# A pipelined attention and FP4 block: 26 of 33 steps taken out of an engine loop and written out with constants

### What is the reference?

```python
def fp4_quant_dequant(x):            # blocks of 16 along the last dimension
    xb = x.reshape(shape[:-1] + (shape[-1] // BLOCK, BLOCK))
    scale = jnp.maximum(jnp.max(jnp.abs(xb), axis=-1, keepdims=True) / 6.0, 1e-12)
    xn = xb / scale
    q = _GRID[jnp.searchsorted(_MID, jnp.abs(xn))] * jnp.sign(xn) * scale
    return q.reshape(shape)
...
q, k, v = x @ Wq + bq, x @ Wk + bk, x @ Wv + bv     # 16 heads of 64
scores = einsum('bhlm', q, k) / 8
out = einsum('blhd', scores, v) @ Wo + bo
...
x = x + attn(layernorm(x))
g = layernorm(x)
h = silu(fp4_linear(g, w_gate)) * fp4_linear(g, w_up)
x = x + fp4_linear(h, w_down)
```

### What does the change do?

The loop is gone. The function `pipeline` calls the body with a Python integer for each of the 33 steps, on SyncE, GpSimd, ScalarE, VectorE and TensorE. All waits compare with constants and all addresses are constants. The order of the work on each engine, its buffers and its semaphores are the same. `DEPTH` is renamed `LAG`, which keeps its value of 4 in the one place where it is still used.

```diff
-    DEPTH = 4
+    LAG = 4
...
         def pipeline(eng, body):
 
-            for i in range(DEPTH):
-                body(i, i % 2)
-            with eng.Fori(DEPTH, NB - 2, 2) as i:
-                body(i, 0)
-                body(i + 1, 1)
-            for i in range(NB - 2, NB + 1):
+            for i in range(NB + 1):
                 body(i, i % 2)
...
             def step(i, s):
-                b = i - DEPTH
+                b = i - LAG
```

### What does the profiler show before the change?

How to read it: one execution, slowest core, us unless ns; L and a number is a source line. 1 busy time by engine, 2 the same in 40 slices (tenths; PEclk the granted TensorE clock), 3 DMA queues, 4 the chain that set the end, 5 groups by cost and what they waited for, 6 DMA issues and landing times.

```text
span 409.0 us, 9190 instructions
## 1 busy us (share of the span) xinstructions
PE 393.0 (96%) x2818; PEld 364.1 (89%) x2818; DVE 355.8 (87%) x969; ACT 242.2 (59%) x569; POOL 115.3 (28%) x271
## 2 busy tenths in 40 slices
PE   4999999999999999999999999999999999999856
PEld 3888899999999999999999999999999999999745
DVE  6477898989898889998988998989888999898996
ACT  4656665666556656665565566655655666556342
POOL 4034122333332223333322233333222333331100
PEclk9999999999999999999999999999999999999998
DMA  8940000000000000000000000000000000000000
GB/s 222 315 136 0 2 2 14 15 13 13 13 13 13 5 8 13 13 13 13 13 13 12 1 13 13 13 13 13 13 13 0 13 13 13 13 13 14 14 15 26
DMA packets 11358, 11.19 MB, mean 27 GB/s; under 512 B 761, under 2 KB 10962, under 8 KB 11346
## 3 DMA queue, kind: packets, MB, share of 16 engines
q1 hardware_dynamic: 11346, 11.04, 9.0%
HBM read 6.84 MB, written 4.19 MB: 27 GB/s over the span
## 4 chain that ended last, share of the span: by engine, by line
PE 89%; DVE 5%; POOL 1%; DMA 1%; ACT 1%; issue 1%; SPq 0%; POOLq 0%
PE ps_m L842 27%; PE ps_h L892 9%; PE ps_gb L828 7%; PE ps_gb L831 7%; PE ps_gb L827 7%; PE ps_h L884 5%; PE ps_x L777 3%; PE ps_m L811 3%; PE ps_up L875 2%; PE ps_up L872 2%; PE ps_gate L872 2%; PE ps_up L871 2%; PE ps_gate L875 2%; PE ps_gate L871 2%; PE ps_x L852 2%; PE ps_x L775 2%
## 5 line engine op out<-in xcount | busy, mean ns | idle before, releaser
L370 ACT COPY GB<-ps_gb 128x512 f32<-128x512 f32 x128 | 75.1, 587 | 102.1 <-PE ps_gb L831 101.7
L842 PE MATMUL ps_m<-GB,A_T 128*128 128x128 f32 x1024 | 135.3, 276 | 0.1
L842 PEld LDWEIGHTS ps_m<-GB,A_T 128*128 128x128 f32 x1024 | 127.5, 191 | 7.0 <-ACT GB L370 5.4
L295 POOL TENSOR_TENSOR var<-mv,eps 128x2 f32<-128x2 f32 x64 | 28.0, 438 | 262.5 <-DVE mv L462 262.5
L827 PE MATMUL ps_gb<-B_hi,G_hi 128*128 128x512 f32 x128 | 61.0, 477 | 0.0
L831 PE MATMUL ps_gb<-B_hi,G_lo 128*128 128x512 f32 x128 | 50.9, 398 | 0.0
L828 PE MATMUL ps_gb<-B_lo,G_hi 128*128 128x512 f32 x128 | 50.9, 397 | 0.0
L892 PE MATMUL ps_h<-wd_T,hz_T 128*128 128x128 f32 x372 | 48.1, 280 | 1.2 <-ACT hz_T L388 1.2
L892 PEld LDWEIGHTS ps_h<-wd_T,hz_T 128*128 128x128 f32 x372 | 45.2, 196 | 1.7 <-ACT hz_T L388 1.7
L298 POOL TENSOR_TENSOR rstd<-var,half 128x2 f32<-128x2 f32 x64 | 44.6, 697 | 5.0
L544 DVE TENSOR_TENSOR h<-ps_up,silu 128x352 f32<-128x352 f32 x62 | 32.5, 524 | 15.0 <-ACT silu L404 14.3
(11 more groups left out here) (149 smaller groups left out, 765.6 us busy)
## 6 DMA issues: line engine op xcount, KB each, us to landing
out_dram<-x_all SPq DMA_DIRECT2D x31, 128.0 KB, 1.7
x_all<-in_L_attn_x_dram SPq DMA_DIRECT2D x1, 3840.0 KB, 16.4
wq_in<-in_L_attn_Wq_dram SPq DMA_DIRECT2D x1, 512.0 KB, 3.7
wk_in<-in_L_attn_Wk_dram SPq DMA_DIRECT2D x1, 512.0 KB, 4.7
wv_in<-in_L_attn_Wv_dram SPq DMA_DIRECT2D x1, 512.0 KB, 6.9
wo_in<-in_L_attn_Wo_dram SPq DMA_DIRECT2D x2, 256.0 KB, 7.7
x_all<-in_L_attn_x_dram SPq DMA_DIRECT2D x2, 128.0 KB, 5.8
ffn_in<-in_L_ffn_w_down_dram SPq DMA_DIRECT2D x1, 176.0 KB, 6.8
```

The costliest lines, as they stand in the source:

```text
L370: nc.scalar.copy(GB[:, c, :], ps_gb[c % 2][:, :]).then_inc(s_gbs, 1)
L842: mm = nc.tensor.matmul(ps_m[:, M_], A_T[:, 4 * c + k, :], GB[:, c, k * D:(k + 1) * D], start=first, stop=last)
```

### What were the times without the change?

| what | value |
|---|---|
| time, median of 3 | 412.27 us |
| span of the profiled execution | 409.0 us |
| PE busy | 393.0 us, 96%, x2818 |
| PEld (weight loads) busy | 364.1 us, 89%, x2818 |
| DVE (VectorE) busy | 355.8 us, 87%, x969 |
| ACT (ScalarE) busy | 242.2 us, 59%, x569 |
| POOL (GpSimd) busy | 115.3 us, 28%, x271 |
| chain that ended last | PE 89%, DVE 5% |
| instruction fetch seen in the trace | 12 packets, 0.15 MB |

### What was predicted before the run?

The prediction took TensorE to bound all 26 changed steps, busy 302.88 of 302.88 us. It added 26 x 0.06 = 1.6 us to 412.27 us, giving 413.9 us, with a range of 412.2 to 415.4 us.

### What happened to the run time?

The kernel needs nearly the same time, 0.44% more.

The kernel with all steps written out takes 414.05 us, against 412.24 us for the kernel before in the same comparison (20 runs each): a ratio of 1.0044, 95% interval 1.0028 to 1.0060. It is slower by 1.8 us, a little over 0.4%. The prediction was 413.9 us.

What follows compares the result with a forecast made beforehand.

Steps and rivals of the forecast that it cites:

- TensorE bounds the steps, and the loop costs it nothing: Steps 4 to 30: TensorE busy 302.88 of 302.88 us, no hole at a loop turn, so removing branch and register arithmetic gains nothing.
- The steps already written out show what the others will cost: Step 30, with constants, takes 11.71 us, 0.06 us over a loop step; all 26 steps take that over, 1.6 us.
- VectorE's saved 0.25 us: Hole ahead of the output's addition, once in two steps; VectorE is busy 273.29 of 302.88 us, so its saving is lost.
- Nothing else moves: Outside the 26 steps: step 4 and the steps before it, and the drain, stay as they are.
- room for the fetch of a longer program: The longer program must be fetched; no row shows that cost, so a little room was left above the forecast.
- The term of 1.6 us: Wait ahead of the first weight load of the sum into ps_m: 26 x 0.06 = 1.6 us added.
- The rival named: 0.06 us belongs to the loop's ends, turns hide about 0.1 us; 13 turns return 1.3 us: 411.0 us; faster by over 0.2%: 0.08.
- steps 2 and 3 of the kernel before run on without holes: Straight code ahead of the loop: said to show no holes beyond the wait ahead of the sum's first weight load.

### Why was the prediction right?

The prediction said 413.9 us, slower by 1.6 us; measured were 414.05 us against 412.24 us, slower by 1.8 us (ratio 1.0044, interval 1.0028 to 1.0060).

**The main cause.** In the written-out program, the wait that is met last ahead of the sum into ps_m, the one for ScalarE's copy of GB, stands on a wait instruction of its own in front of TensorE's weight load. The load then starts 0.11 us after the copy's end instead of 0.05 us. TensorE has no slack (busy for 302.88 of 302.88 us over these steps), so every step lasts 11.71 us instead of 11.65 us; over the 26 steps that left the loop the two traces differ by 304.54 - 302.89 = 1.65 us. Putting the wait on a separate instruction in the looping kernel, with nothing written out, also gave steps of 11.71 us and 1.25 us more time (interval 0 to 1.9 us). Two written-out programs with the wait on the matmul, one by swapping two lines, one by moving the other wait elsewhere, both had steps of 11.65 us. On one chip, the change took 416.71 us and these two 414.86 and 414.76 us, so the wait's place was worth 1.85 to 1.95 us of time; their traces differ by 1.84 us over 30 steps. So it is the place of the late wait and not the constants, the missing loop or the longer program that makes the step longer.

**TensorE bounds the steps, and the loop costs it nothing.** Right. A kernel in which ScalarE, VectorE, GpSimd and SyncE were written out and TensorE kept its loop had steps of 11.65 us and took 412.72 us (ratio 0.9990, interval 0.9964 to 1.0015). Steps of 11.65 us follow each other across every turn of the loop, and a fully written-out program without the late wait's extra instruction has 11.65 us as well. The Trainium skill, "Runtime: NRT & Kernel Launch", section "Instruction fetch mechanics", warns that a taken branch whose target is not in the current window of two pages forces a fetch and stalls the engine, and calls this one reason why kernels prefer full unrolling. The trace of the loop shows no fetch at every turn: the instruction queue whose packets grow with TensorE's program (22 to 23 with it written out) has 6 in the whole execution of the kernel before, for 13 turns. The case that the page warns of is not met here, and unrolling gained nothing.

**The steps already written out show what the others will cost.** Right, and this carried the forecast. Step 30 of the kernel before, which has constants, took 11.71 us. The prediction read the 0.06 us at the right place, the wait ahead of the first weight load of the sum, where the reason changes from the copy of GB to "issue". 26 x 0.06 us gave 1.6 us, and the same stretch measured 1.65 us. What it lacked was the mechanism: it put the cost down to "what a step with constants costs", while the swap of two lines takes it away with the constants in place.

**VectorE's saved 0.25 us is lost in its slack.** Right: writing out VectorE together with ScalarE, GpSimd and SyncE left the step at 11.65 us.

**Nothing else moves ("Step 4 and the steps before it, and the drain, stay as they are").** Not shown for the measured comparison, and wrong as a statement on the program. In its two profiles the start came 0.85 us earlier after the change and the last part took 2.0 us longer. Once more, in six runs on another occasion, the same program took 416.71 us, 4.3 us over the kernel before and above the 415.4 us that the prediction gave as its upper end. Its steps were again 11.71 us; the other 2.6 us fit the start, where the load of the second weight (512 KB) took 6.9 us instead of 3.8 us and TensorE waited 2.8 us for it. Of six profiles in which TensorE's program is written out in full, five have this: the load takes 6.5 to 7.9 us, and the first product G B begins at 21.7 to 23.1 us. The five profiles in which TensorE loops for all or part of the steps have 4.3 to 5.1 us and 18.8 to 20.1 us, among them one with TensorE written out up to step 15. The one exception is the first profile of the change itself, with 3.8 us and 17.9 us. With the shorter steps and this late start, written-out kernels took 414.8 to 415.1 us, ratio 1.0045 to 1.0055. The prediction left room for the fetch of a longer program; no fetch is seen up to 15 us, by which the start is already late.

**How much of the hit is luck.** The term of 1.6 us was read rightly and is shown. That the total came to 413.9 us as well needed the rest to sum to nearly nothing, and no row stood behind that. With the late start of the other profiles the same forecast would have missed by 2.8 us.

**What stays open.** Why a long program of TensorE makes a weight's load late is not settled. The records show no packet of instruction fetch in the first 15 us in any of the kernels, so a collision with a fetch is not seen. That half the added length brings no delay, and that one profile of the full length has none, would fit the place of buffers in memory; this was not tried. The same program took 412.8 to 415.9 us in the 20 runs of the measured comparison and 416.0 to 417.6 us in the six later ones, so the late start was hardly in most of the 20; what differed between the two occasions is not known.

**The rival named.** It was that the 0.06 us belong to the neighbourhood of the loop's ends, that the loop's turns cost TensorE a hidden 0.1 us each, and that the time would be 411.0 us. Both halves fell: all 26 steps after the change stand idle for 0.25 us ahead of the weight load (6.6 us in 26 waits), and a written-out program with the wait on the matmul has the same 11.65 us a step as the loop.

**A reading that was off.** The prediction said that steps 2 and 3 of the kernel before run on without holes beyond the one named. Step 2 has another, in which TensorE waits for VectorE. No fetch is in it, and nothing of the sum rests on it:

```profile
37.58 0.55 PE L763 MATMUL ps_gate<-ident,ffn_y 128*128 128x128 f32 x3 [0.38 <-DVE ffn_tail L526]
```

### What carries over to other kernels?

When part of a pipeline already has the form that a change gives to the rest, read the step's length there and multiply; here that gave 1.6 us where 1.65 us came in the steps. Whether the rest of the time stays still is a question of its own; here it did not, when the same program ran on another occasion. Ahead of an instruction of the bounding engine that waits for two semaphores, see which wait it carries itself: the one that is met last belongs on it, and the one long met on an earlier instruction, which here was worth 0.06 us a step. Before a loop is written out, look whether its turns cost the bounding engine anything; here they cost nothing, and the written-out kernels with equally short steps took 1.9 to 2.5 us longer than the kernel before, with a late start in the profile of each.

### What did the runs show of the hardware?

A weight load behind a separate wait instruction started 0.11 us after the end of the awaited copy (0.12 us in the looping kernel that was given such an instruction), one whose matmul held the wait itself 0.05 us after. Waits on a register and on a constant were each seen with either interval. In the profile of a written-out kernel the idle time behind the separate instruction stands as "issue", without the copy's name.

The loop's turn, with its branch and arithmetic on registers, cost TensorE nothing that a step's length shows (11.65 us with it, 11.65 us without it). The instruction queue whose packets grow with TensorE's program had 6 in the whole execution of the looping kernel, for 13 turns, and 22 to 23 with all steps of TensorE written out.

The load of 512 KB for the second weight took 3.8 to 7.9 us from issue to landing, issued by the same code at 2.7 us. The values from 6.5 us up came in five of the six profiles with TensorE written out in full, and in none of the other five. The same program had 3.8 us in one profile and 6.9 us in another.
